# Recurrent layer of a small language model: the fp32 state made on GpSimd, one product moved behind the new cell, longer loop rounds

### Which function is being tuned?

```python
def _lstm_dir(x, Wi, Wh, b):
    def step(carry, xt):
        h, c = carry
        zg = xt @ Wi + h @ Wh + b
        i, f, g, o = jnp.split(zg, 4, axis=-1)
        c = jax.nn.sigmoid(f) * c + jax.nn.sigmoid(i) * jnp.tanh(g)
        h = jax.nn.sigmoid(o) * jnp.tanh(c)
        return ((h, c), h)
    _, hs = lax.scan(step, (h0, h0), jnp.swapaxes(x, 0, 1))
    return jnp.swapaxes(hs, 0, 1)
# per expert: hf = _lstm_dir(h, wif, whf, bf); hb = the same over the reversed tokens
```

### Which lines change?

The fp32 state `l_h` is made by GpSimd (instead of VectorE), which waits for the opened gate and the tanh and signals on a new semaphore; VectorE waits for that before it makes the low part. The output gate's scaling (`l_opened`) is issued behind the new cell instead of ahead of `l_fresh`. The loops of VectorE and ScalarE hold four steps (`STEPS`), that of TensorE two (`PE_STEPS`); `STEPS` was 2, and TensorE's loop held one.

```diff
--- before.py
+++ after.py
@@ -1,3 +1,5 @@
+import itertools
+
 import numpy as np
 from contextlib import ExitStack
 
@@ -744,7 +746,8 @@
 COLS = QUARTER // HALVES
 AHEAD = 32
 STATE = 208
-STEPS = 2
+STEPS = 4
+PE_STEPS = 2
 SUPER = 64
 
 
@@ -1247,12 +1250,14 @@
         h = c.sb(mem, "l_h", [P, 2, UNITS])
         past = c.sb(mem, "l_past", [P, 2, 2, UNITS, SUPER])
         sems = {}
-        for what in ("seeded", "summed", "z_made", "gated", "cell_made", "squashed", "state_made", "kept"):
+        for what in ("seeded", "summed", "z_made", "gated", "cell_made", "squashed", "state_made", "kept", "h_made"):
             sems[what] = [nc.alloc_semaphore(f"{what}_{d}") for d in range(2)]
         dve_step = [nc.alloc_semaphore(f"products_{d}") for d in range(2)]
         xin_in = [[nc.alloc_semaphore(f"xin_{d}_{q}") for q in range(2)] for d in range(2)]
         past_out = [nc.alloc_semaphore(f"past_{q}") for q in range(2)]
         chunks = nc.alloc_semaphore("chunks_begun")
+        OWN = 5
+        opened_made = dve_step
         strips = [(j, half) for j in range(4) for half in range(HALVES)]
 
         def strip(j, half):
@@ -1315,9 +1320,9 @@
 
             @block.tensor
             def _(pe):
-                with pe.Fori(0, steps) as s:
-                    for d in range(2):
-
+                with pe.Fori(0, steps // PE_STEPS) as r:
+                    for u, d in itertools.product(range(PE_STEPS), range(2)):
+                        s = r * PE_STEPS + u
                         pe.wait_ge(sems["seeded"][d], s + 2 * AHEAD)
                         pe.wait_ge(sems["state_made"][d], s + 1)
                         for n, (e, k, part, half) in enumerate(passes):
@@ -1373,7 +1378,6 @@
                     return turned[:, d, :].rearrange("p (g r) -> p g r", r=32)[:, :, 0:KT * ROWS].rearrange(
                         "p g (k r) -> p g k r", r=ROWS)[:, :, :, EXPERTS * part:EXPERTS * (part + 1)]
 
-                OWN = 5
                 with dve.Fori(0, steps // STEPS) as r:
                     for u in range(STEPS):
                         s = r * STEPS + u
@@ -1385,16 +1389,17 @@
                                                     ALU.add).then_inc(sems["summed"][d], 1)
                             dve.wait_ge(sems["gated"][d], s * 2 + 1)
                             nc.vector.tensor_tensor(kept[:, d, :], gate(d, 1), cell[:, d, :], ALU.mult).then_inc(dve_step[d], 1)
-                            nc.vector.tensor_scalar(opened[:, d, :], gate(d, 2), held[:, :], None, ALU.mult).then_inc(dve_step[d], 1)
                             dve.wait_ge(sems["gated"][d], s * 2 + 2)
                             nc.vector.tensor_tensor(fresh[:, d, :], gate(d, 0), gate(d, 3), ALU.mult).then_inc(dve_step[d], 1)
+                            dve.wait_ge(dve_step[d], s * OWN + 3)
+                            nc.vector.tensor_tensor(cell[:, d, :], kept[:, d, :], fresh[:, d, :], ALU.add).then_inc(sems["cell_made"][d], 1)
+                            nc.vector.tensor_scalar(opened[:, d, :], gate(d, 2), held[:, :], None, ALU.mult).then_inc(dve_step[d], 1)
                             dve.wait_ge(dve_step[d], s * OWN + 4)
-                            nc.vector.tensor_tensor(cell[:, d, :], kept[:, d, :], fresh[:, d, :], ALU.add).then_inc(sems["cell_made"][d], 1)
                             dve.wait_ge(sems["squashed"][d], s + 1)
-                            nc.vector.tensor_tensor(columns(d, 0), units(opened[:, d, :]), units(squashed[:, d, :]), ALU.mult)
-                            dve.wait_ge(sems["kept"][d], s + 1)
-                            nc.vector.tensor_tensor(h[:, d, :], opened[:, d, :], squashed[:, d, :], ALU.mult).then_inc(dve_step[d], 1)
+                            nc.vector.tensor_tensor(columns(d, 0), units(opened[:, d, :]), units(squashed[:, d, :]), ALU.mult
+                                                    ).then_inc(dve_step[d], 1)
                             dve.wait_ge(dve_step[d], s * OWN + 5)
+                            dve.wait_ge(sems["h_made"][d], s + 1)
                             nc.vector.tensor_tensor(columns(d, 1), units(h[:, d, :]), columns(d, 0),
                                                     ALU.subtract).then_inc(sems["state_made"][d], 1)
 
@@ -1408,6 +1413,10 @@
                         s = big * (2 * SUPER) + (r + q * SUPER)
                         for d in range(2):
                             at = r if d == 0 else r * (-1) + (SUPER - 1)
+                            pool.wait_ge(opened_made[d], s * OWN + 4)
+                            pool.wait_ge(sems["squashed"][d], s + 1)
+                            nc.gpsimd.tensor_tensor(h[:, d, :], opened[:, d, :], squashed[:, d, :], ALU.mult).then_inc(sems["h_made"][d], 1)
+                            pool.wait_ge(sems["h_made"][d], s + 1)
                             pool.wait_ge(sems["state_made"][d], s + 2)
                             nc.gpsimd.tensor_copy(past[:, d, q, :, bass.ds(at, 1)].rearrange("p n a -> p (n a)"),
                                                   h[:, d, :]).then_inc(sems["kept"][d], 1)
```

### Where does the old version spend its time?

How to read it: one execution, slowest core, us unless ns; L and a number is a source line. 1 busy time by engine, 2 the same in 40 slices (tenths; PEclk the granted TensorE clock), 3 DMA queues, 4 the chain that set the end, 5 groups by cost and what they waited for, 6 DMA issues and landing times. The chain is left out here.

```text
span 16530.5 us, 1239063 instructions
## 1 busy us (share of the span) xinstructions
PE 14176.8 (86%) x554512; PEld 10074.6 (61%) x554512; DVE 10655.0 (64%) x44622; ACT 5956.9 (36%) x20124; POOL 987.4 (6%) x4295
## 2 busy tenths in 40 slices
PE   6988688788788788699999999999999999999975
PEld 5656222322322322488888888888888888888842
DVE  4875675676576576466666666666666666666622
ACT  3224365265265266133333333333333333333321
POOL 0000000000000000001010101010101010101000
PEclk8999799899899899899999999999999999999988
DMA  0000000100100100200000000000000000000000
GB/s 5 18 16 1 5 0 21 34 0 9 46 0 4 51 0 1 74 9 10 9 10 9 10 9 10 9 10 9 10 9 10 9 10 9 10 9 10 6 31 35
DMA packets 203563, 227.36 MB, mean 14 GB/s; under 512 B 19280, under 2 KB 185664, under 8 KB 195136
## 3 DMA queue, kind: packets, MB, share of 16 engines
q1 hardware_dynamic: 196640, 206.38, 4.2%
q0 software_dynamic: 6688, 17.84, 0.4%
HBM read 138.14 MB, written 84.97 MB: 13 GB/s over the span
## 5 line engine op out<-in xcount | busy, mean ns | idle before, releaser
L1327 PE MATMUL banks<-l_wh,l_state 128*16 128x128 f16 x524288 | 8047.4, 219 | 907.5 <-DVE l_state L1398 799.2
L1327 PEld LDWEIGHTS banks<-l_wh,l_state 128*16 128x16 f16 x524288 | 7365.3, 90 | 1589.8 <-DVE l_state L1398 834.5
L1035 DVE TENSOR_REDUCE r_best<-banks 128x1 f32<-128x512 f32 x3840 | 2423.5, 685 | 570.6 <-PE banks L1028 555.8
L1348 ACT ACTIVATE l_gates<-l_z 128x24 f32<-128x24 f32 x4096 | 911.4, 223 | 4540.5 <-DVE l_z L1384 4522.0
L1165 ACT ACTIVATE t_probs<-banks 128x1024 f32<-128x1024 f32 x2048 | 2020.5, 1022 | 1060.9 <-PE banks L1131 1056.2
L1394 DVE TENSOR_TENSOR l_state<-l_opened,l_squashed 128x8 f16<-128x8 f32 x4096 | 806.7, 197 | 1123.4 <-ACT l_squashed L1356 1123.4
L1387 DVE TENSOR_TENSOR l_kept<-l_gates,l_cell 128x8 f32<-128x8 f32 x4096 | 686.0, 167 | 1195.6 <-ACT l_gates L1348 1195.6
L1382 DVE STREAM_TRANSPOSE l_turned<-banks 128x128 f32<-128x128 f32 x4096 | 1290.9, 315 | 242.9 <-issue 155.0
L1131 PE MATMUL banks<-g_qs,g_ks 99*128 (+1 forms) x4096 | 1277.1, 398 | 192.7 <-PEq L64 155.6
L1356 ACT ACTIVATE l_squashed<-l_cell 128x8 f32<-128x8 f32 x4096 | 854.4, 209 | 1547.5 <-DVE l_cell L1392 1547.5
L1028 PE MATMUL banks<-g_ks,g_qs 96*128 96x512 bf16 x3840 | 1338.4, 393 | 0.1
(11 more groups left out here) (259 smaller groups left out, 9668.2 us busy)
## 6 DMA issues: line engine op xcount, KB each, us to landing
projections<-p_stage SPq DMA_DIRECT2D x128, 512.0 KB, 3.2
l_xin<-projections SPq DMA_DIRECT2D x1024, 64.0 KB
hidden_states<-l_past POOLq DMA_DIRECT2D x128, 128.0 KB, 3.3
b_past<-hidden_states SPq DMA_DIRECT2D x16, 1024.0 KB
m_weights<-in_L_ffn_w SPq DMA_DIRECT2D x192, 64.0 KB, 1.8
f_wi<-in_L_ffn_lstm_wi_f SPq DMA_DIRECT2D x4, 1024.0 KB, 5.0
f_wi<-in_L_ffn_lstm_wi_b SPq DMA_DIRECT2D x4, 1024.0 KB, 7.0
w_raw<-in_L_ffn_lstm_wh_f SPq DMA_DIRECT2D x4, 1024.0 KB
```

What stands on the lines that cost most here:

```text
L1035: c.nc.vector.tensor_reduce(self.best[:, m:m + 1], c.psum[:, MAX_BANK + m % MAX_RING, :], AX, ALU.max).then_inc(c.reduced, 1)
L1327: last = nc.tensor.matmul(c.psum[32 * j:32 * j + ROWS * HALVES, d, 0:COLS], state[:, d, at:at + ROWS * HALVES], wh[:, part, d, e, k, first ...
L1348: nc.scalar.activation(gates[:, d, 0:3 * UNITS], z[:, d, 0:3 * UNITS], ACT.Sigmoid, scale=1 / PRODUCT).then_inc(sems["gated"][d], 1)
```

### What were the times without the change?

| what | before |
|---|---|
| time, median of 3 runs | 16531.33 us |
| the profiled execution: its own time, its span | 16532.16 us, 16530.5 us |
| busy share of the span: TensorE, VectorE, ScalarE, GpSimd | 86%, 64%, 36%, 6% |
| LSTM matmuls (L1327): busy; idle before them, nearly all until L1398 | 8047.4 us; 907.5 us |
| one direction's matmuls of one step, in the timeline | 1.96 us |
| fp32 state (L1396), GpSimd's copy of it (L1412), mean | 159 ns, 199 ns |
| opened output gate (L1388), mean | 225 ns |
| granted TensorE clock, 7480 to 16500 us of the span | 0.99 |

### What was expected?

The prediction took the LSTM as bound by its recurrence, 4.36 us a step for 2048 steps. Chain and loop terms summed to -0.08 us a step, -164 us; buffer transfers added 55, leaving -109 us: 16,420 us, between 16,260 and 16,640.

### Faster or slower?

Change in run time: +0.83%.

The changed kernel takes 16666.44 us (median of 4 runs, 16651.4 to 16674.78) where the kernel before takes 16531.54 us (median of 4 runs): 1.0083 times as long, with a 95% interval of 1.0067 to 1.0099. It is slower by 135 us. The profiled execution has a span of 16663.1 us.

What follows compares the result with a forecast made beforehand.

Steps and rivals of the forecast that it cites:

- What binds: Each direction's recurrence, VectorE's and ScalarE's chain plus 1.96 us of matmuls; TensorE idles 907.5 us waiting for the low part.
- The product `l_fresh` starts 0.11 us earlier: On VectorE, `l_fresh` no longer queues behind `l_opened` and could start about 0.03 us behind its gate, saving about 0.11 us.
- GpSimd's product in the chain costs 0.08 us a step: Between tanh and low part: GpSimd's start, product and 0.04 us back put the low part at 0.39 us, not 0.31.
- Longer rounds save 0.05 us a step: VectorE's loop-back idles 0.20 us per round; half as many rounds and TensorE loop-backs save about 0.05 us a step.
- The transfers at the ends of the buffers cost 55 us: GpSimd issues four transfers each 64 steps, 3 us against about 2 to spare; some 1.7 us lost, 32 times, +55 us.
- the strongest way to the other side: GpSimd's product reaching VectorE 0.1 us later every step: +205 us, 16,625 us; slower overall was given chance 0.28.

### Why was the prediction wrong?

The main cause of the loss is that GpSimd makes the fp32 state: with that alone put back on VectorE the kernel took 16,433 us, 234 us less than the changed kernel and 96 less than the kernel before, measured beside it. It went in two ways. With the transfers of the full buffers issued by SyncE instead of GpSimd it took 16,579 us, so 87 us are stalls in which VectorE waits for a product while GpSimd issues transfers. The other 147 us are the step itself: in direction 1, which binds, the low part of the f16 state, which VectorE makes last and TensorE waits for, starts 0.45 us behind the tanh instead of 0.38 us, and 0.07 us by 2048 steps are 143 us.

The forecast was 109 us less, 16,420 us; measured were 135 us more. Step by step:

- **What binds** (the recurrence, with TensorE waiting for the low part): right. The loss of 135 us shows as 136 us more idle time of TensorE ahead of these matmuls.
- **The product `l_fresh` starts 0.11 us earlier**: right; the tanh ends 1.54 us behind the transpose instead of 1.65. Overlooked was the other half of the move. The scaled output gate now ends just 0.10 us before the tanh, so the high part waits for both, and it starts 0.10 us behind the tanh instead of 0.03. With the state on VectorE the chain was therefore only 0.04 us shorter (1.92 us instead of 1.96).
- **GpSimd's product in the chain costs 0.08 us a step**: this step failed by size. It is 0.08 us in direction 0 and 0.14 us in direction 1, and direction 1 binds: its cycle is 4.34 us, the other's 4.20 us. The product itself was about as fast as forecast (203 ns where 0.20 us was taken), and it started sooner (0.08 us behind the tanh in direction 0 and 0.14 us in direction 1; 0.15 was taken). The loss is in the hand-over: 0.10 us from the product's end to the low part where 0.04 us was taken. So the 0.08 us of direction 0 came out by luck: the sooner start made up for the later hand-over. Much of it is the order of waits. Of an operation's two waits one stands on an instruction ahead of it, and in direction 1 that was the late one (tanh, fp32 state) each time; with the late wait put on the operation and the early one on an instruction of its own ahead of it, the low part of direction 1 started 0.06 us sooner and the kernel took 16,559 us, 107 us less. The Trainium skill, in "Perfetto Trace Analysis", section "Identifying Dependency Chains", says that an instruction which waits on several engines may get extra waiting instructions ahead of it; the trace has them here, and prices one at about 0.06 us when the late wait stands on it.
- **Longer rounds save 0.05 us a step**: this step failed outright. Alone on the kernel before they cost 75 us (16,604 us), and with four steps on VectorE and ScalarE and TensorE's loop as before it was the same (16,611 us). The forecast took every idle 0.20 us behind a loop-back of VectorE as paid and as fixed. It was neither: a loop-back of the kernel before added 0.10 us to a step of direction 1, and with rounds of four its idle time was 0.40 us and it added 0.31 us, so half as many cost more. In the changed kernel the idle time is 0.31 us and the addition 0.18 us, so that rounds of four come out about even with rounds of two: some 15 us are won of the 102 forecast. For TensorE's loop-backs the forecast had no time at all, and none shows. TensorE's start in direction 1, 0.15 us behind the low part where direction 0 has 0.05, is no loop-back: it stayed in every step with two steps in TensorE's loop. There too the late wait stands on an instruction ahead of the first weight load; no run changed that.
- **The transfers at the ends of the buffers cost 55 us**: right in kind and too small. The forecast took 1.7 us a stall, though its own 3 us of issuing less 2 us to spare leave 1 us. Measured, a stall is 2.2 us: GpSimd had 1.5 us to spare behind a loop-back, and it spent 0.63 us ahead of the first transfer, which no term held, and 3.00 us on the four. Behind seven of the 31 stalls comes a pass of matmuls at half clock, 1.4 us longer. Together that is some 78 us by the trace, and 87 us by the run in which SyncE issued the transfers.

The forecast had named the strongest way to the other side: a GpSimd product that reaches VectorE 0.1 us later. It came so by 0.06 us, by the hand-over and not by a slower product.

The sum of the misses: 0.06 us a step in the chain (0.03 us won was forecast, 0.03 us lost was measured; 123 us), some 85 us in the loops and 32 us at the buffers make 240 us, and the forecast of -109 us was off by 244.

### What carries over to other kernels?

An operation that is handed to an idle engine in the middle of a recurrence costs, as here, that engine's start (0.08 to 0.14 us), the way back (0.10 us) and everything else that the engine does in order (2.2 us at each end of a buffer), so look first at what it does once in 64 steps. An operation with two waits should have the late one on itself and the early one on something ahead of it (0.06 us a step here). That holds where the early one ends well ahead: where it ended 0.10 us before the late one, an added instruction made a product 0.06 us later. What a loop-back costs is measured for the very loop, in the step that binds: four steps in a round were worse than two here, and eight better.

### What did the runs show of the hardware?

VectorE's loop-back left 0.20, 0.40 and 0.30 us of idle time with two, four and eight steps of the same instructions in the round. In the trace the time from the branch's end to the next instruction is 0.14 us with two steps and 0.24 us in every longer round, the changed kernel's too; with four steps of these instructions the branch itself also starts 0.10 us later. Why isn't settled by any run here.

A stall can take TensorE's clock with it. After waits of 2.54 us for the low part the passes at 12557 and at 12840 us of the changed kernel differed. The granted clock of three stretches (the stretch, its length, busy us and instruction count of TensorE's matmuls and weight loads, VectorE, ScalarE and GpSimd, then the clock, the DMA share and GB/s):

```profile
12840.00:12842.00 2.00, 1.85 (x72) 1.85 (x76) 1.28 (x9) 0.70 (x4) 0.40 (x2) 0.50 0.37 94
12845.00:12847.00 2.00, 1.54 (x115) 1.36 (x106) 1.39 (x9) 0.70 (x4) 0.40 (x2) 1.00 0.24 88
12557.00:12559.00 2.00, 1.78 (x128) 1.78 (x128) 1.33 (x8) 0.70 (x4) 0.40 (x2) 1.00 0.32 84
```

Behind the stall at 12840 us the clock stood at 0.50, which is 1.2 of 2.4 GHz, and was full again by 12845; behind the one at 12557 it stayed full. VectorE's waits for the matmuls between 8000 and 16000 us show how often that happened:

```profile
DVE l_turned L1386 <- PE banks L1332: 9.8, 7, 1.5
```

Seven of the 31 stalls, up to 1.5 us each, thus some 10 us in all. In the kernel with the late waits on the operations the idle time ahead of these passes was 2.47 us, hardly shorter, and 21 of the 31 passes took over 3 us, some 33 us in all. Why it is these stalls and not the others stays open.
